# Heads of a four-layer attention block in another order, fewer weight loads, and another placing of constants and first transfers

### What is the reference?

```python
def _L0_conv_ref(x, w_in, w_qk, w_out, rel_bias):
    ...
    q, k = (qk[..., :f], qk[..., f:])
    sim = jnp.einsum('bhnd,bhmd->bhnm', q, k)
    ...
    sim = (sim + bias) * scale
    attn = jax.nn.softmax(sim, axis=-1)
    out = jnp.einsum('bhnm,bhmd->bhnd', attn, v)
    out = out.transpose(0, 1, 3, 2)
    out = jnp.einsum('bhft,ch->bcft', out, w_out)
    return out
...
x = x + _L0_conv_ref(_gn(x), L0_conv_w_in, L0_conv_w_qk, L0_conv_w_out, L0_conv_rel_bias)
x = x + _L1_conv_ref(_gn(x), L1_conv_w_qkv, L1_conv_w_out, L1_conv_b_out)
x = x + _L2_conv_ref(_gn(x), L2_conv_w_qkv, L2_conv_w_out)
x = x + _L3_conv_ref(_gn(x), L3_conv_Wq, L3_conv_bq, L3_conv_Wk, L3_conv_bk, L3_conv_Wv, L3_conv_bv, L3_conv_Wo, L3_conv_bo, L3_conv_sigma)
```

### Which lines change?

`head(n)` maps the n-th head in turn to its number: per eight heads 0, 2, 4, 6, 1, 3, 5, 7. Scores, exponentials and values read `q_st`, `k_st` and `v_sb` by that number, and the row maxima are stored so that the groups agree. Output weights are then loaded each with one DMA in their own order instead of eight (`w_out0`: one for four). Of the constant rows of `k_st`, buffer 1 is filled on VectorE as f32 words, and buffer 2 on GpSimd after `w_in_big`; before, both were filled on VectorE as bf16. For unit 0, SyncE issues the high parts of q and k and the low part of q; ScalarE issues the mid parts of both and the low part of k; before, q went by SyncE and k by ScalarE. `TIMES`, `LOAD_AT`, `LAGS` and `FILLS` have new numbers throughout: 786 filling matmuls instead of 653, with some now ahead of the first items (the one before the second mean, the first projections and so on). The order of the loads changes with them: `bias_table` stands behind the first stack transfers on SyncE's queue.

```diff
 
 
+def head(n):
+
+    return 8 * (n // 8) + 2 * (n % QUAD) + n // QUAD % 2
+
...
-    "gn_stats": {0: [-218.25], 1: [-73.04], 2: [120.17], 3: [315.6], 4: [2255.64], 5: [3875.76], 6: [5347.51],
...
+    "gn_stats": {0: [-365.79], 1: [-187.61], 2: [-68.16], 3: [39.4], 4: [2135.31], 5: [4069.24], 6: [5775.6],
...
-BIAS_ROWS = (-388.78, -315.79)
-LOAD_AT = (564.92, 835.87, 962.9, 1481.65, 3415.89, 1888.06, 5449.1, 14160.4)
+BIAS_ROWS = (-469.35, -436.13)
+LOAD_AT = (834.87, 1080.92, 1099.04, 1471.81, 3663.84, 2123.95, 5787.73, 15364.94)
...
 FILLS = {
-    ("proj", 1, "xr"): 6, ("gn_mean", 2): 1, ("proj", 1, "qk"): 11, ("scores", 0, 1): 3, ("scores", 0, 2): 13,
...
+    ("gn_mean", 1): 24, ("proj", 0, "xr"): 20, ("proj", 0, "qk"): 15, ("proj", 0, "v"): 5, ("gn_mean", 2): 23,
+    ("proj", 1, "xr"): 11, ("proj", 1, "qk"): 11, ("scores", 0, 0): 12, ("scores", 0, 1): 2, ("scores", 0, 2): 2,
...
+        def k_ones(i):
+            return k_st[i][KROWS:KROWS + MROWS, :, :].rearrange("p h n -> p (h n)").bitcast(F32)
+
         def misc_filled(item):
             return MISC_AT[item] + 1
...
-            def by_quad(dst, w):
-
-                return tuple((dst[g * QROWS:(g + 1) * QROWS, m, :],
-                              bass.AP(w.tensor, (2 * m * QUAD + g) * D * C, [[QUAD * D * C, 2], [C, D], [1, C]]))
-                             for m in range(CT) for g in range(QUAD))
-
...
                 if what == "w_out0":
-                    for g in range(QUAD):
-                        src = bass.AP(w_out0.tensor, g * IMG, [[QUAD * IMG, 2], [0, D], [1, IMG]])
-                        sp.dma_start(w_out_rep[g * QROWS:(g + 1) * QROWS], src).then_inc(w_out_loaded, 16)
+                    src = bass.AP(w_out0.tensor, 0, [[IMG, 8], [0, D], [1, IMG]])
+                    sp.dma_start(w_out_rep[:], src).then_inc(w_out_loaded, 16)
                 if what == "l1_out":
-                    for dst, src in (*by_quad(w1_out_sb, w1_out), (col_bias[:, 0, :], b1_out)):
+                    for dst, src in ((w1_out_sb[:], tiles(w1_out)), (col_bias[:, 0, :], b1_out)):
                 if what == "l2":
-                    for dst, src in ((w2_sb[:], tiles(w2)), *by_quad(w2_out_sb, w2_out)):
+                    for dst, src in ((w2_sb[:], tiles(w2)), (w2_out_sb[:], tiles(w2_out))):
...
-                    for side in ((0,) if u == 0 else (0, 1) if layer_of(u) == 0 else (item[2],)):
+                    for side in ((0, 1) if layer_of(u) == 0 else (item[2],)):
                         if kind == "split1":
                             stack(u, side, (0,), high_done, n_split1[item])
                         else:
-                            stack(u, side, (1,), mid_done, n_split2[item])
-                            stack(u, side, (2,), low_done, n_split2[item])
+                            if u:
+                                stack(u, side, (1,), mid_done, n_split2[item])
+                            if u or side == 0:
+                                stack(u, side, (2,), low_done, n_split2[item])
...
-            k_ones = k_st[0][KROWS:KROWS + MROWS, :, :].rearrange("p h n -> p (h n)").bitcast(F32)
-            constants = [(ones_mean[:], 1.0 / (TOK * GROUP)), (minus_half[:], -0.5), (lift[:], LIFT), (k_ones, TWO_ONES)]
+            constants = [(ones_mean[:], 1.0 / (TOK * GROUP)), (minus_half[:], -0.5), (lift[:], LIFT), (k_ones(0), TWO_ONES)]
...
                                 .then_inc(big_done, 1)
+                        pool.wait_ge(big_done, TT)
+                        pool.memset(k_ones(2), TWO_ONES).then_inc(k_ones_done, 1)
+                        pool.wait_ge(k_ones_done, 2)
...
-            def k_rows(part):
-
-                for j, one in enumerate(KBLOCKS):
+            def stack_rows(side, part):
+
+                for j, one in enumerate((QBLOCKS, KBLOCKS)[side]):
                     if one == part:
-                        act.dma_start(k_st[0][j:KROWS:len(KBLOCKS), 0:8, :], (high, mid, low)[part][:, 1, 0:1, :])\
-                           .then_inc(stack_loaded[1], 16)
+                        act.dma_start((q_st, k_st)[side][0][j:KROWS:len(QBLOCKS), 0:8, :],
+                                      (high, mid, low)[part][:, side, 0:1, :]).then_inc(stack_loaded[side], 16)
 
...
                     copy(dst, src).then_inc(high_done, 1)
-                    if u == 0:
-                        act.wait_ge(high_done, 1)
-                        k_rows(0)
...
                         if u == 0:
                             act.wait_ge(mid_done, 1)
-                            k_rows(1)
+                            stack_rows(0, 1)
+                            stack_rows(1, 1)
                             act.wait_ge(low_done, 1)
-                            k_rows(2)
+                            stack_rows(1, 2)
                     else:
...
-                    act.dma_start(q_st[turn_of(u) % NSTACK][KROWS:KROWS + MROWS, nh * item[2]:nh * (item[2] + 1), :],
+                    heads = slice(item[2], 8, 2) if la == 0 else slice(nh * item[2], nh * (item[2] + 1))
+                    act.dma_start(q_st[turn_of(u) % NSTACK][KROWS:KROWS + MROWS, heads, :],
                                   max_t[(n - 1) % 2][0:rows])\
...
             v.memset(idle_bf[:], 0.0).then_inc(idle_ready, 1)
-            for i in range(1, NSTACK):
-                v.memset(k_st[i][KROWS:KROWS + MROWS, :, :], 1.0).then_inc(k_ones_done, 1)
+            v.memset(k_ones(1), TWO_ONES).then_inc(k_ones_done, 1)
...
-                        v.tensor_reduce(out=neg_max[turn_of(u) % 2][:, :, 2 * j:2 * j + 2].rearrange("p q h -> p h q"),
+                        v.tensor_reduce(out=neg_max[turn_of(u) % 2][:, :, head(2 * j):head(2 * j) + 3:2].rearrange("p q h -> p h q"),
-                        v.tensor_reduce(out=neg_max[turn_of(u) % 2][:, :, j],
+                        v.tensor_reduce(out=neg_max[turn_of(u) % 2][:, :, j if la == 0 else head(j)],
-                    v.tensor_tensor(s, s, both_tiles(bias_table, j), ALU.add).then_inc(biased, 1)
+                    v.tensor_tensor(s, s, both_tiles(bias_table, head(j)), ALU.add).then_inc(biased, 1)
...
-                        mm(s[:, :], ident_bf[:], both_tiles(bias_qk, j), start=True, stop=True)
+                        mm(s[:, :], ident_bf[:], both_tiles(bias_qk, head(j)), start=True, stop=True)
                     if la < 2:
-                        keys = k[0:KROWS, j, ::-1] if la == 0 else k[0:KROWS, j, :]
+                        keys = k[0:KROWS, head(j), ::-1] if la == 0 else k[0:KROWS, head(j), :]
                         for t in range(2):
-                            ins = mm(s[:, t * TOK:(t + 1) * TOK], q[0:KROWS, j, t * P:(t + 1) * P], keys,
+                            ins = mm(s[:, t * TOK:(t + 1) * TOK], q[0:KROWS, head(j), t * P:(t + 1) * P], keys,
                                      start=la == 1, stop=True, skip_group_check=True)
...
-                        queries = q[0:rows, j, ::-1] if la == 0 else q[0:rows, j, :]
+                        queries = q[0:rows, head(j), ::-1] if la == 0 else q[0:rows, head(j), :]
-                            ins = mm(o[h * QROWS:(h + 1) * QROWS, to:to + width], vv[:, tile, quad * QUAD + h, :], moving,
+                            ins = mm(o[h * QROWS:(h + 1) * QROWS, to:to + width], vv[:, tile, head(quad * QUAD + h), :], moving,
```

More of the change, by code:

```diff
@@ L289 @@
-    "normalise": {0: [1725.44, 1940.77], 1: [3361.53, 3420.15], 2: [4175.6, 4728], 3: [5368.92, 5812.47],
[4 rows of a table removed]
-    "turn_back": {0: [1979.54], 1: [3671.34], 2: [4758.71], 3: [6201.61], 4: [6781.17, 8371.72], 5: [9437.94, 10040.38],
-        6: [11064.27, 11509.52], 7: [12590.92, 13399.68], 8: [15033.48, 15051.94], 9: [16063.82, 16141.02],
-        10: [16865.37, 17138.85], 11: [18417.05, 19142.09]},
-    "out": {0: [2221.74], 1: [3843.5], 2: [4880.84], 3: [6275.05], 4: [8384.72], 5: [10330.29], 6: [11893.35],
-        7: [13806.7], 8: [15262.68], 9: [16304.11], 10: [17325.68], 11: [19219.14]},
@@ L299 @@
-    "v_middle": {8: [11921.73], 9: [13047.17], 10: [15892.49], 11: [16248.28]},
-    "v_store": {12: [17844.45], 13: [18108.28], 14: [19973.41], 15: [20079.47]},
-    "v_columns": {12: [17885.16], 13: [19368.37], 14: [20360.18], 15: [20468.71]},
-    "axial_scores": {12: [17718.17], 13: [18058.53], 14: [19243.37], 15: [20082.82]},
-    "axial_turn": {12: [18208.2], 13: [19264.01], 14: [20244.38], 15: [20297.79]},
-    "axial_rows": {12: [18517.56], 13: [19392.39], 14: [20478.11], 15: [20733.72]},
@@ L305 @@
-    "axial_cols": {12: [18772.71], 13: [19706.97], 14: [20776.33], 15: [20776.34]},
-    "axial_out": {12: [20286.09], 13: [20296.38], 14: [20877.26], 15: [20994.46]},
-}
-BIAS_ROWS = (-388.78, -315.79)
-LOAD_AT = (564.92, 835.87, 962.9, 1481.65, 3415.89, 1888.06, 5449.1, 14160.4)
+    "gn_stats": {0: [-365.79], 1: [-187.61], 2: [-68.16], 3: [39.4], 4: [2135.31], 5: [4069.24], 6: [5775.6],
```

(131 more changed lines are left out.)

15 lines of the change are left out of this document (removed), and 98 rows, old and new, of the table TIMES.

### What did one profiled run look like?

One profiled execution on the slowest core, in us unless ns is written; L12 is line 12 of the kernel. 1 busy time (PEld: TensorE's weight loads), 2 busy tenths in 40 slices (PEclk: granted clock), 3 DMA queues, 4 the chain that ended last, 5 costly groups with the idle time before them and its releaser, 6 DMA issues.

```text
span 311.3 us, 8112 instructions
## 1 busy us (share of the span) xinstructions
PE 286.2 (92%) x3091; PEld 228.1 (73%) x3091; DVE 217.9 (70%) x477; ACT 153.5 (49%) x279; POOL 102.8 (33%) x212
## 2 busy tenths in 40 slices
PE   7288979898979999999998999999999999999995
PEld 4266865775747777777786776678878888888885
DVE  6873988788949856786786876668578646854541
ACT  3213054364624486585394766757645645625120
POOL 6112202148511582294492341425252300201000
PEclk9559999999979999999999999999999999999999
DMA  4743713025550060033042161554353020100312
GB/s 122 212 165 100 226 47 95 15 62 152 154 160 8 2 186 19 4 104 101 3 132 74 43 196 48 145 154 125 111 164 89 4 71 34 37 0 34 103 67 69
DMA packets 32302, 28.32 MB, mean 91 GB/s; under 512 B 4280, under 2 KB 30816, under 8 KB 32264
## 3 DMA queue, kind: packets, MB, share of 16 engines
q1 hardware_dynamic: 31032, 27.25, 30.0%
q10 hardware_dynamic: 1232, 0.56, 0.7%
HBM read 8.68 MB, written 2.12 MB: 35 GB/s over the span
## 4 chain that ended last, share of the span: by engine, by line
PE 78%; DVE 6%; issue 5%; DMA 3%; SPq 2%; ACT 2%; POOL 2%; ACTq 2%; POOLq 0%
PE m_ps L1314 12%; PE o_ps L1416 9%; PE o_ps L1255 8%; PE s_ps L1342 6%; PE m_ps L1321 6%; PE t_ps L1383 6%; PE m_ps L1438 4%; PE m_ps L1450 3%; PE s_ps L1351 3%; PE t_ps L1388 3%; DMA k_st<-low 3%; SPq L719 2%; PE m_ps L1476 2%; DVE k_st L1017 2%; PE m_ps L1467 2%
## 5 line engine op out<-in xcount | busy, mean ns | idle before, releaser
L975 ACT ACTIVATE prob<-t_ps,lift 128x512 f32<-128x512 f32 x128 | 83.8, 683 | 54.8 <-DVE t_ps L1136 26.4
L1128 DVE TENSOR_REDUCE neg_max<-s_ps 128x2 f32<-128x512 f32 x96 | 62.9, 682 | 17.4 <-PE s_ps L1342 17.1
L1255 PE MATMUL o_ps<-idle_bf 128*128 128x104 bf16 x653 | 52.3, 211 | 0.0
L1314 PE MATMUL m_ps<-xn,w_sb 128*128 128x256 f32 x192 | 45.8, 383 | 0.6 <-issue 0.6
L1255 PEld LDWEIGHTS o_ps<-idle_bf 128*128 128x128 bf16 x653 | 41.4, 98 | 6.6 <-issue 1.6
L1342 PE MATMUL s_ps<-k_st,q_st 96*128 96x256 bf16 x192 | 36.3, 275 | 3.9 <-DMA k_st<-low 3.8
L1314 PEld LDWEIGHTS m_ps<-xn,w_sb 128*128 128x128 f32 x192 | 34.8, 190 | 5.3 <-issue 0.7
L1416 PE MATMUL o_ps<-prob,v_sb 128*32 128x256 f32 (+2 forms) x768 | 36.4, 318 | 0.3
L1383 PE MATMUL t_ps<-q_st,k_st 98*128 98x256 bf16 x192 | 35.1, 273 | 0.3 <-ACT prob L975 0.2
L845 POOL TENSOR_TENSOR o_pair<-o_turned,inv_sum 128x128 f32<-128x128 f32 x40 | 16.0, 402 | 56.7 <-DVE inv_sum L1145 56.3
L1416 PEld LDWEIGHTS o_ps<-prob,v_sb 128*32 128x32 f32 x768 | 18.2, 110 | 10.4 <-issue 4.4
(11 more groups left out here) (115 smaller groups left out, 460.3 us busy)
## 6 DMA issues: line engine op xcount, KB each, us to landing
q_st<-high SPq DMA_DIRECT2D x24, 128.0 KB
k_st<-high SPq DMA_DIRECT2D x24, 128.0 KB
w_sb<-in_w SPq DMA_DIRECT2D x3, 768.0 KB, 5.2
q_st<-mid SPq DMA_DIRECT2D x16, 128.0 KB
k_st<-mid SPq DMA_DIRECT2D x16, 128.0 KB
bias_kq<-bias_dram SPq DMA_DIRECT2D x1, 1536.0 KB, 8.3
x_in<-in_x SPq DMA_DIRECT2D x4, 256.0 KB, 3.5
q_st<-low SPq DMA_DIRECT2D x8, 128.0 KB
```

The source lines that it names most:

```text
L975: nc.scalar.activation(prob[(n - 1) % NPROB][:], t_ps[(n - 1) % 2][:, :], ACT.Exp, scale=SCALE, bias=lift[:]).then_inc(exp_done, 1)
L1128: v.tensor_reduce(out=neg_max[turn_of(u) % 2][:, :, j], in_=s_ps[(n - 1) % 2][:, :].rearrange("p (q k) -> p q k", q=2), axis=AX.X, op=ALU. ...
L1255: mm(o_ps[(quad - 1) % 2][:, 512 - FILL_COLS:512], idle_bf[:], idle_bf[:, 0:FILL_COLS], start=False, stop=True, skip_group_check=True)
L1314: ins = mm(bank[:, et * TOK:(et + 1) * TOK], w[:, ct, col + et * P:col + (et + 1) * P], xu[:, ct, :], start=ct == 0, stop=ct == CT - 1)
```

### How long did it take before?

| what | us |
|---|---|
| time, median of 3 runs | 310.56 (309.82 to 311.31) |
| the profiled execution's own time | 313.15 |
| its span | 311.3 |
| TensorE busy (filling matmuls of L1255 among it, 653 of them) | 286.2 (92%) |
| VectorE busy | 217.9 (70%) |
| ScalarE busy | 153.5 (49%) |
| GpSimd busy | 102.8 (33%) |
| the two fills of `k_st` on VectorE (L1017), together | 6.9 |
| first matmul of the first mean (L1279) starts | 11.03 |
| first projection (L1294) starts | 16.09 |
| first scores of unit 0 (L1338) start | 29.29 |

### Faster or slower?

Change in run time: -3.5%.

| | before | changed |
|---|---|---|
| time, median | 310.94 us (4 runs, 309.82 to 313.43) | 300.45 us (4 runs, 300.0 to 300.8) |
| ratio to before, 95% interval | | 0.9651 (0.9591 to 0.9712) |
| profiled execution: its time, its span | 313.15, 311.3 us | 300.8, 298.9 us |
| TensorE busy | 286.2 us | 289.2 us |
| filling matmuls of the tables | 653 | 786 |

A forecast was written before the change was run, and what follows sets the result against it. The opening was taken as bound by TensorE's wait for the first image's group sums behind two k_st fills. Terms: 310.6 - 4.6 - 1.5 - 0.6 + 1.0 = 304.9 us; predicted 304.6 us, range 300.5 to 308.6.

The forecast's parts named there:

- merged weight loads free SyncE, seldom on the chain: nothing: On SyncE's queue: one DMA per output weight frees a queue seldom on the chain, counted as no gain.
- The fills of `k_st`: In the opening: first image's group sums no longer wait for two 3.47 us VectorE fills; first mean about 4.6 us sooner.
- The clock by the opening fillers: In the opening: fillers between the first matmuls, which ran at half clock; up to 2.3 us, counted as 1.5 us.
- the 0.6 for the transfers: First stack transfers, ending with ScalarE's queue: ScalarE issues five where it issued six, counted as 0.6 us gained.
- Given back by late fillers: From the third layer's last two images on: some 85 added fillers take 3.9 us, of which 1 us counted as lost.
- GpSimd's third fill: On GpSimd: the third fill moves behind the first w_in_big and should hide; no time counted.
- the order of heads: In the attention heads: the new order leaves every matmul and its shape alone; no time counted.
- The bias table's later load: Behind the first stacks: delays first exponentials and second image's stacks; with all late fillers paid, 313 us; slower given 0.05.

### Why was the prediction right in direction and too small?

I forecast 304.6 us (300.5 to 308.6); the kernel takes 300.45 us, a gain of 10.5 us where I had 6.0. The main cause of the measured gain is two parts of the diff. They are the new fills of the constant rows of `k_st` (half as many, wider elements, and one of two moved off VectorE) and the merged weight loads (one DMA instead of eight). Put alone on the kernel before, the fills gave 307.36 us, a ratio of 0.9888, and the loads 306.76 us, a ratio of 0.9862; together they gave 300.19 us and 0.9654, and the whole change gives 0.9651.

**The step that failed: "merged weight loads free SyncE, seldom on the chain: nothing".** They are worth around half of the gain: 4.1 us when added alone (306.76 us against 310.81) and 7.2 us when added to the new fills (300.19 against 307.36). In the kernel before, eight DMAs for the third layer's `w_out` kept SyncE's queue from 73.45 to 78.74 us, 0.66 us each. The transfers that stack q and k of unit 4 (the second layer's first image) stood behind them, the last was issued at 86.64 us, TensorE waited for it, and the clock was granted at half behind the wait. With the loads merged alone, the last one went out 5.5 us sooner; the sixth turn of an attention output (its transposition on VectorE) started 7.0 us sooner and the last addition of the output bias 6.1 us sooner, in the traced executions. With the eight loads kept, but issued behind those stacks, the kernel took 307.91 us against 310.92, and with the loads split again in the changed kernel (eight DMAs for each `w_out`, four for the first layer's) it took 307.94 us instead of 300.45. I passed over the share of SyncE's queue on the chain that ended last, 2% of the span. But 2% is 6 us, and most of it stands in one piece, from 81.1 us to the issue of the last stack transfer at 86.64. The stack transfers had begun at 78.84 us, directly behind the eight loads. What stands behind a long item on such a queue comes late; the chain names the late item, not what stood ahead of it. The Trainium skill (DMA: Bandwidth & Descriptors, Rules for kernel authors) advises one transfer over all partitions rather than transfers to disjoint halves, as these run on the same DMA engines; the runs agree with the advice, with 5.29 us of queue for eight DMAs against 0.76 us for one, though what these two figures measure is the time to issue and not the sharing of engines.

**The fills of k_st: right in mechanism.** The f32 fill took 1.76 us on VectorE, as I had estimated from GpSimd's 1.80, against 3.47 us for the same bytes as bf16. The Trainium skill (VectorE: DVE Perf Modes, Zero memsets can be issued as uint32) says that a fill costs by the element and not by the byte, and this pair agrees. With the fills alone on the kernel before, the first mean started at 6.42 us instead of 11.03, the 4.6 us that I had forecast, and the first scores 5.0 us sooner. For the changed kernel I had summed 6.7 us for the opening; it brought 5.1 us at the first scores. In its traced execution the first mean moved by 2.8 us (11.03 to 8.24) and not 4.6, since the bias-row matmuls ahead of it took 3.58 us instead of 1.88; the rest of the opening gave 2.3 us where I had 2.1.

**The clock by the opening fillers: 1.5 us, too small for the opening, and not seen at the end.** The first projection did take 0.93 us instead of 2.06. From its start to the first scores the changed kernel takes 10.49 us (24.20 - 13.71), and both the kernel before and the same with the two parts take 13.2: 2.7 us less, where I had 2.1 together with the 0.6 for the transfers. Beside the kernel with the two parts alone the first scores nevertheless gain only 0.2 us (24.20 against 24.40), as the first mean started 1.7 us later behind the slow bias rows (8.24 against 6.55) and the stretch from it to the first projection took 0.8 us longer. With the loads split again the changed kernel's bias rows took 1.88 us, and the first scores started at 21.65. At the end no gain shows, 300.45 us against 300.19. What I had not seen is that the new tables depend on their fillers: without the 121 of them in the opening the changed kernel takes 305.73 us.

**Given back by late fillers: 1.0 us, about right, but only half of what the tables do.** From the 28th turn of an attention output (the last of the third layer's first image) to the last addition of the output bias, the changed kernel takes 92.04 us (295.64 - 203.60), and the kernel before with both parts, which has the old tables, 90.80 us (295.72 - 204.92), 1.2 us less. From the sixth turn to the 28th it is the other way round, 118.24 us against 119.37. The new tables win 1.1 us in the middle, of which I had nothing, and lose it again; this is read from one execution of each.

**What went right without a number:** GpSimd's third fill cost nothing that shows, and neither did the order of heads within the sum of all that is new beside the two parts. The bias table's later load, which I had named as the strongest way to a slower kernel, held nothing up that shows: only 0.4 us of DMA waits ahead of scores are left in the changed kernel, where there were 3.8.

What stays open: first, whether the two parts add up. By the medians they gain 3.5 and 4.1 us alone and 10.6 us together. The spans of the traced executions give 7.0, 6.0 and 12.3 us, but with a long execution of the kernel before (313.15 us, the median being 310.81) and the shortest of four for the fills alone (306.06, the median being 307.36). A half clock of the kernel before, behind the wait at 87 us, is missing in the trace of the fills alone, which by my reading accounts for 1.3 us; why it was missing, with a wait of 2.6 us in the same place, isn't shown. Second, what the order of heads, the tables and the new dealing out of the first stacks each do was not tried, and their sum is known only between executions whose bias rows took 3.58 us (the changed kernel) and 1.89 us (the two parts alone).

### What carries over to other kernels?

A queue that issues DMAs one after another is a resource with a length in time: before calling a few small loads free, look at what stands behind them on their queue and whether a wait of the busiest engine ends with that. Where loads can't be merged, moving them behind the transfers that are waited for can be worth nearly as much: here 3.0 us for one of two groups moved, against 4.1 us for all of them merged. A wait of a busy TensorE is to be priced with the slow clock that can stand behind it. A schedule that closes waits with fillers must be judged with them: taking them out of one that was made for them cost 5 us, and another schedule without them was as fast. And a gain is better read from the medians than from two traces: here the traced spans differ by 12.4 us and the medians by 10.5.
